# A second expert feed-forward split into 24 and 8 token tiles, with the first part routed inside the attention

## The chip, the cores and the metric

One core of one Trainium2 chip runs the kernel. The metric is device time in microseconds (us), lower is better. The engines are TensorE (PE; PEld is its weight load), VectorE (DVE), ScalarE (ACT), GpSimd (POOL) and SyncE (SP), which here only issues DMAs; a q behind the name (PEq, DVEq, SPq) is the engine's queue.

## The reference

Input x is 4 batches of 1024 tokens of 128 values, 32-bit. There are 14 experts with a hidden width of 256, and 16 heads of 8 values.

```python
x = x + 0.5 * ffn(layernorm(x))
x = x + attention(layernorm(x))        # rope on q and k, softmax over all 1024 tokens, w_out
x = x + 0.5 * ffn(layernorm(x))        # the same weights again

def ffn(x):                            # every token goes to one expert
    logits = x @ router_w
    e = argmax(logits); p = softmax(logits)[e]
    return p * (gelu(x @ w1[e] + b1[e]) @ w2[e] + b2[e])
```

## The kernel before

Tokens lie in 32 tiles of 128, eight per batch; a chunk is four tiles. The program has four stages, each a block with one hand-written stream per engine: `ffn_stage`, `project_stage`, `attention_stage`, and `ffn_stage` again. Engines wait for each other through semaphores only, and each runs its stream in order, so the order of the work is the order in which the program lists it.

**Feed-forward.** Routing goes in two halves of 16 tiles. TensorE turns the normalised tiles and multiplies them with the router; VectorE picks the expert (`choose`), TensorE sums the choices with two matmuls (`sum_choices`), VectorE makes from them the count of blocks per expert (`divide`) and each token's slot and each block's expert (`place`). POOL scatters the rows, one indirect DMA per tile, to `slots_in` in memory, where each expert owns whole blocks of 128 rows. 60 blocks follow in rounds of six (`RING`), which SP loads and stores. For block k TensorE transposes the rows (`turn`), two steps later multiplies with w1 (`up`), and four steps later with w2 (`down`); ScalarE copies the transposed rows and does gelu, and VectorE copies the block's expert's 642 columns of weights and biases from `m.wx` into a ring slot `m.wblk` (line 689) and adds b2 to the result (`keep`, line 674). VectorE loads the numbers of the experts into registers, four blocks at a time (line 679). The blocks are a loop: twelve written out, then four passes of twelve, whose waits are computed from the loop variable. POOL then gathers the rows back, an indirect DMA per tile (line 380), VectorE adds them to x with half the probability (line 390), and SP stores the output.

**Attention.** 16 groups (four batches of four groups of four heads) go through positions; a position holds, for one block of 128 keys, eight scores matmuls (S, line 1157), sixteen matmuls of the exponentials with V (V, line 1171), and up to eight matmuls (M, line 1066) of which VectorE takes the maxima (line 1107) for a later group. They are in the order `"MSMSMSMSMMSSMSMSV"`. An M or another turn takes one of four banks in rotation. ScalarE does the exponentials (line 1232). Maxima run one to two groups ahead, so positions 6 to 9 of group 14 and all of group 15 have none. There the three first batches get their output projection (`heads`: transposes, VectorE copy, line 1110; `out`: matmuls, line 1075, VectorE sum, line 1113) and, in group 15, their norm and the routing of the first half: normalised tiles (line 171), turns, copies and logits (line 237). What is left of the routing, batch 3 above all, is done at the start of the second feed-forward, ahead of its blocks.

## Time and profile before

| | |
|---|---|
| three runs, median | 1097.16 us (1095.57 to 1099.37) |
| the profiled execution | 1098.07 us, its span 1096.3 us, mean TensorE clock 0.934 |
| TensorE busy | 966.1 us, 88% of the span |
| VectorE busy | 884.6 us, 81% |
| ScalarE busy | 681.5 us, 62% |
| POOL busy | 211.1 us, 19% |
| scatters, gathers (POOL) | 64 of 1013 ns, 64 of 1005 ns |

How to read it: the span is one execution as the hardware profiler took it, from the first instruction to the last; all times on a timeline count from its start. The busy shares are averages over stages with different limits. L1107 is line 1107 of the kernel. The clock is the share of TensorE's full clock that was granted, 1.00 for 2.4 GHz and 0.50 for 1.2 GHz.

### The profile page before, as it was taken

The page shows a single profiled execution, that of the slowest core. Times are in us where ns is not written, and L with a number is a line of the kernel's source. Part 1 is how long each engine was busy: PE and PEld are TensorE (multiplying, and loading weights), DVE is VectorE, ACT ScalarE, POOL GpSimd, SP SyncE. Part 2 cuts the span into 40 slices and gives each one's busy share as a digit, 9 for nine tenths or more (in the row PEclk, how much of TensorE's full clock was granted, in tenths as well). Part 3 has the DMA queues.
Part 4 walks back from the last instruction along what each step waited for, and adds up shares of the span by engine and source line. Part 5 has one row for each costly group of instructions (what it writes and reads, how often), then busy time and mean ns, then how long its engine had stood idle before and what let it go on. Part 6 is the DMA issues. An engine that isn't in the chain of part 4 may idle for free. (4 is left out here: it accounts for less than half of the span.)

```text
span 1096.3 us, 16515 instructions
## 1 busy us (share of the span) xinstructions
PE 966.1 (88%) x5702; PEld 443.2 (40%) x5702; DVE 884.6 (81%) x1836; ACT 681.5 (62%) x1507; POOL 211.1 (19%) x274
## 2 busy tenths in 40 slices
PE   4479578799999999999999999999999998965980
PEld 3379544113333333333333333333333334444980
DVE  5657679899989989899899898989989984555772
ACT  1168437206777777777777777777777775733860
POOL 2662377400000000000000000000000000137255
PEclk9999878658999999999999999999999999986995
DMA  9944316912102012021020220201202000054544
GB/s 300 236 142 136 90 39 217 277 54 45 46 1 45 14 33 46 1 46 40 7 46 2 45 46 1 46 18 29 45 1 46 2 1 4 1 145 131 156 139 115
DMA packets 96780, 77.63 MB, mean 71 GB/s; under 512 B 14505, under 2 KB 79045, under 8 KB 96709
## 3 DMA queue, kind: packets, MB, share of 16 engines
q1 hardware_dynamic: 92613, 68.32, 23.6%
q0 software_dynamic: 4096, 8.40, 2.6%
q8 instruction: 40, 0.66, 0.2%
q14 instruction: 31, 0.25, 0.1%
HBM read 43.96 MB, written 31.06 MB: 68 GB/s over the span
## 5 line engine op out<-in xcount | busy, mean ns | idle before, releaser
L1107 DVE TENSOR_REDUCE half_maxima<-turn 128x1 f32<-128x512 f32 x1024 | 626.6, 681 | 65.2 <-PE turn L1066 65.2
L1232 ACT ACTIVATE shared<-scores 128x512 f32<-128x512 f32 x1004 | 512.1, 603 | 216.7 <-PE scores L1157 215.7
L1066 PE MATMUL turn<-k_stacks,q_stacks 96*128 96x512 bf16 x1024 | 389.2, 400 | 9.1 <-DMA k_stacks<-k_parts 6.9
L1157 PE MATMUL scores<-q_stacks,k_stacks 99*128 99x512 bf16 x1004 | 360.2, 381 | 2.3 <-ACT shared L1232 1.0
L1066 PEld LDWEIGHTS turn<-k_stacks,q_stacks 96*128 96x128 bf16 x1024 | 100.1, 98 | 252.6 <-DVE half_maxima L1107 154.8
L1157 PEld LDWEIGHTS scores<-q_stacks,k_stacks 99*128 99x128 bf16 x1004 | 97.8, 98 | 130.0 <-ACT shared L1232 72.3
L1171 PE MATMUL av<-shared,v_group 128*32 128x512 f32 x1024 | 123.1, 598 | 0.0
L1171 PE MATMUL av<-shared,rope_tables 128*32 128x512 f32 x1024 | 123.1, 598 | 0.0
L1334 POOL TENSOR_TENSOR maxima_negated<-zeros,maxima 128x32 f32<-128x32 f32 x16 | 4.0, 252 | 477.4 <-DVE maxima L1091 477.4
L380 POOL DMA_INDIRECT attn_tokens<-slots_out,slot_indices x64 | 64.3, 1005 | 74.6 <-DMA slots_out<-scratch 51.5
L263 POOL DMA_INDIRECT slots_in<-attn_tokens,slot_indices x64 | 64.8, 1013 | 66.1 <-DVE slot_indices L334 47.8
L689 DVE COPY shared<-shared 128x642 f32 x120 | 62.0, 522 | 13.0 <-DVE scratch L674 11.5
L514 ACT ACTIVATE shared<-turn,shared 128x128 f32<-128x128 f32 x160 | 50.1, 364 | 16.1 <-PE turn L584 15.0
L584 PE MATMUL turn<-shared 128*128 128x128 f32 x320 | 49.5, 278 | 0.8 <-DVE shared L689 0.8
L1171 PEld LDWEIGHTS av<-shared,rope_tables 128*32 128x32 f32 x1024 | 26.7, 109 | 55.4 <-issue 55.0
L1171 PEld LDWEIGHTS av<-shared,v_group 128*32 128x32 f32 x1024 | 26.7, 109 | 55.0 <-issue 55.0
L584 PEld LDWEIGHTS turn<-shared 128*128 128x128 f32 x320 | 42.8, 194 | 1.0 <-ACT shared L521 1.0
L596 PE MATMUL av<-shared 128*128 128x128 f32 x240 | 36.8, 275 | 0.1
L596 PE MATMUL scores<-shared 128*128 128x128 f32 x240 | 36.6, 275 | 0.0
L674 DVE TENSOR_TENSOR scratch<-av,shared 128x128 f32<-128x128 f32 x60 | 17.4, 289 | 20.6 <-PE av L596 20.1
L390 DVE SCALAR_TENSOR_TENSOR x_tokens<-attn_tokens,half_probability,x_tokens 128x128 f32<-128x128 f32 x64 | 17.9, 345 | 17.7 <-DMA attn_tokens<-slots_out,slot_indices 17.7
L596 PEld LDWEIGHTS av<-shared 128*128 128x128 f32 x240 | 31.8, 193 | 0.5 <-issue 0.5
(154 smaller groups left out, 746.2 us busy)
## 6 DMA issues: line engine op xcount, KB each, us to landing
q_stacks<-q_parts SPq DMA_DIRECT2D x16, 576.0 KB
k_stacks<-k_parts SPq DMA_DIRECT2D x48, 192.0 KB
scratch<-slots_in SPq DMA_DIRECT2D x20, 384.0 KB, 3.6
slots_out<-scratch SPq DMA_DIRECT2D x20, 384.0 KB, 2.6
q_parts<-shared SPq DMA_DIRECT2D x18, 256.0 KB, 4.3
q_parts<-attn_tokens SPq DMA_DIRECT2D x18, 256.0 KB, 5.1
slots_in<-zeros SPq DMA_DIRECT2D x2, 1920.0 KB, 12.8
shared<-in_L_ffn_w_dram SPq DMA_DIRECT2D x2, 1792.0 KB, 13.9
```

What stands on the lines that cost most here:

```text
L263: pool.indirect_dma_start(m.slots_in[h].rearrange("n p d -> (n p) d"), bass.IndirectOffsetOnAxis(m.slot_i[:, t:t + 1], 0), m.rows[:, t // ...
L380: pool.indirect_dma_start(m.rows[:, t // LT, t % LT, :], None, m.slots_out[t // HT].rearrange("n p d -> (n p) d"), bass.IndirectOffsetOnAx ...
L390: dve.scalar_tensor_tensor(out=m.x[:, b, i, :], in0=m.rows[:, b, i, :], scalar=m.half_p[:, t:t + 1], in1=m.x[:, b, i, :], op0=ALU.mult, op ...
L514: last = act.activation(m.hid[:, i, c, :], own[i][:, P * (c + 1):P * (c + 2)], ACT.Gelu, bias=m.wblk[:, i, B1 + c:B1 + c + 1])
L584: last = pe.matmul(own[i][:, P * (c + 1):P * (c + 2)], m.wblk[:, i, W1 + c * P:W1 + (c + 1) * P], m.xT[:, i, :], start=True, stop=True)
L596: last = pe.matmul(yb[i], m.hid[:, i, c, :], m.wblk[:, i, W2 + c * D:W2 + (c + 1) * D], start=(c == 0), stop=(c == FC - 1))
L689: dve.tensor_copy(m.wblk[:, n % RING, :], m.wx[:, experts[n], :]).then_inc(w_copied, 1)
L1066: last = pe.matmul(out, m.qs[0:SHIFT, uu, h, qt * P:(qt + 1) * P], m.ks[0:SHIFT, uu, h, c * HALF:(c + 1) * HALF], start=True, stop=True)
L1107: dve.tensor_reduce(m.half_maxima[:, uu % 2, j % NC, j // NC:j // NC + 1], src, AX.X, ALU.max)\
L1157: pe.matmul(bank[:, :], m.ks[0:KROWS, u, h, s * P:(s + 1) * P], m.qs[0:KROWS, u, h, c * HALF:(c + 1) * HALF], start=True, stop=True).then_ ...
L1171: last = pe.matmul(m.av[0][32 * h:32 * h + 32, :], m.vgroup[u % 2][:, s, h, at:at + 32], m.probs[:, s % 2, h, c * HALF:(c + 1) * HALF], st ...
L1232: act.activation(m.probs[:, s % 2, h, c * HALF:(c + 1) * HALF], bank[:, :], ACT.Exp, scale=SCALE).then_inc(exp_done, 1)
```

## The change

The second feed-forward becomes a part of the attention's block, in a class of its own (`LastFeedForward`), and is split in 24 tiles (batches 0 to 2) with 37 blocks and 8 tiles (batch 3) with 21 blocks, all written out. The output projection, the norm and the logits of batches 0 to 2 are put between the maxima of the groups of the batch that follows (`extras`; each entry is inserted at place 2 of its position's list, a second one at place 5). The routing of the 24 tiles is at positions 6 and 7 of group 14, their scatter on POOL in group 15. The expert weights for it are loaded over the attention's stacks as these come free. TensorE runs the 37 blocks straight behind the attention, with the projection, norm and routing of batch 3 between them; the first 20 blocks' w1 is copied by POOL, the others' by VectorE. The w2 and b2 of a block are read in place, at an address from a register, so TensorE loads the experts' numbers too. POOL scatters batch 3, gathers the 24 tiles when part one is stored and the other 8 when part two is. In the second feed-forward four banks in place of six take turns. The first feed-forward keeps its 60 blocks in two halves; its loop is written out, VectorE copies 258 columns in place of 642, and w2 and b2 are read in place as well. The cleared `slots_in` has 37 and 30 blocks in place of 30 and 30. The core of the diff:

```diff
+SPLIT = (24, 8)
+SIZES = ((6, 6, 6, 5, 5, 5, 4), (4, 6, 6, 5))
+NB = [sum(sizes) for sizes in SIZES]
+HB_IN = (max(HB, NB[0]), max(HB, NB[1]))
+POOL_COPIES, ROOTS_AT = 20, 10
+HEADS_AT, XN_AT, CHOOSE_AT = 2, 11, 15
+assert all(n >= t + E - 1 for n, t in zip(NB, SPLIT))
...
@@ -404,11 +410,15 @@
     def blocks(eng, step):
-        for k in range(2 * RING):
-            step(k, k)
-        with eng.Fori(1, BLOCKS // (2 * RING)) as it:
-            for i in range(2 * RING):
-                step(it * 2 * RING + i, i)
+        for k in range(BLOCKS):
+            step(k, k % (2 * RING))
+    def load_experts(engine, experts, pair, n):
+        _, experts[n:n + 4] = nc.values_load_multi_w_load_instructions(
+            m.block_e[0:1, 2 * RING * pair + n:2 * RING * pair + n + 4], engines=[engine], min_val=0, max_val=E - 1,
+            skip_runtime_bounds_check_because="the routing counts experts up to E and takes the least of that and E - 1")
...
-            def down(k, i):
+            experts = [None] * (2 * RING)
+            def down(k, n):
+                i, e = n % RING, experts[n]
                 pe.wait_ge(gelu_done, k + 1)
                 if late(k, 2):
                     pe.wait_ge(y_kept, k - 1)
                 for c in range(FC):
-                    last = pe.matmul(yb[i], m.hid[:, i, c, :], m.wblk[:, i, W2 + c * D:W2 + (c + 1) * D],
+                    last = pe.matmul(yb[i], m.hid[:, i, c, :], m.wx[:, e, W2 + c * D:W2 + (c + 1) * D],
...
-            def load_experts(pair, n):
-                _, experts[n:n + 4] = nc.values_load_multi_w_load_instructions(
-                    m.block_e[0:1, pair, n:n + 4], engines=[mybir.EngineType.DVE], min_val=0, max_val=E - 1,
-                    skip_runtime_bounds_check_because="the routing counts experts up to E and takes the least of that and E - 1")
+                dve.tensor_tensor(m.yblk[:, n // RING, i, :], yb[i], m.wx[:, experts[n], B2:B2 + D], ALU.add).then_inc(y_kept, 1)
             experts = [None] * (2 * RING)
             def step(k, n, full):
@@ -686,18 +639,14 @@
                 if late(k, RING):
                     dve.wait_ge(y_kept, k - RING + 1)
-                dve.tensor_copy(m.wblk[:, n % RING, :], m.wx[:, experts[n], :]).then_inc(w_copied, 1)
+                dve.tensor_copy(m.wblk[:, n % RING, 0:W2], m.wx[:, experts[n], 0:W2]).then_inc(w_copied, 1)
                 if late(k, DOWN):
...
+    def load_weights(self, sp, exp_done):
+        m = self.m
+        sp.wait_ge(exp_done, GH * NC * LT * (NG * B - 2))
+        sp.dma_start(m.up_w[:, :, 0:F], self.w1.rearrange("e p f -> p e f")).then_inc(self.experts_loaded, 16)
+        sp.wait_ge(exp_done, GH * NC * LT * (NG * B - 1))
+        for c in range(FC):
+            sp.dma_start(m.down_w[:, :, c * D:(c + 1) * D], self.w2[:, c * P:(c + 1) * P, :].rearrange("e p d -> p e d"))\
+                .then_inc(self.experts_loaded, 16)
+        sp.dma_start(m.down_w[:, :, FC * D:], self.b2.unsqueeze(0).to_broadcast([P, E, D])).then_inc(self.experts_loaded, 16)
+        sp.wait_ge(self.rt.scattered[0], 16 * SPLIT[0])
+        self.load(sp, 0)
+        self.load(sp, 1)
...
+    def sync(self, sp):
+        m, small = self.m, len(SIZES[0])
+        for n in range(len(self.rounds)):
+            across = n < small <= n + 2
+            if n + 2 < len(self.rounds) and not across:
+                sp.wait_ge(self.block_turned, self.end(n))
+                self.load(sp, n + 2)
+            self.store(sp, n)
+            if across:
+                if n + 2 == small:
+                    sp.wait_ge(self.rt.scattered[1], 16 * SPLIT[1])
+                self.load(sp, n + 2)
+        for i in range(2):
+            sp.wait_ge(self.round_stored[i], 16 * len(range(i, len(self.rounds), 2)))
+        for b in range(B):
+            for c in range(NC) if b == B - 1 else [None]:
...
+    def gpsimd(self, nc, pool, pv_done):
+        experts = [None] * (2 * RING)
+        pool.wait_ge(self.experts_loaded, 16 * (2 + FC))
+        pool.wait_ge(self.biases_copied, 1)
+        pool.wait_ge(self.rt.r, self.rt.ROUTING)
+        pool.wait_ge(pv_done, LT * NG * B + 1)
+        for k in range(POOL_COPIES):
+            if k % 4 == 0:
+                self.load_experts(nc, mybir.EngineType.Pool, experts, 0, k)
+            self.copy_weights(pool, k, experts, self.w_copied_pool)
+            if k == ROOTS_AT:
+                layer_norm_roots(pool, self.m, self.rt, B - 1)
+        for c in range(SPLIT[0] // 4, TILES // 4):
+            self.rt.scatter(pool, c)
+        rounds = 0
+        for h in range(2):
+            rounds += len(SIZES[h])
+            for i in range(2):
+                pool.wait_ge(self.round_stored[i], 16 * len(range(i, rounds, 2)))
+            for q in range(SPLIT[0] // 4) if h == 0 else range(SPLIT[0] // 4, TILES // 4):
+                self.gather(pool, q)
...
+    def scalar(self, act):
+        m, rt = self.m, self.rt
+        for h in range(2):
+            for i in range(NB[h] + self.UP):
+                k = self.first(h) + i
+                if i < NB[h]:
+                    act.wait_ge(self.block_turned, k + 1)
+                    act.activation(m.xT2[:, k % RING, :], self.own[k % 4][:, 0:P], ACT.Copy).then_inc(self.block_kept, 1)
+                if i >= self.UP:
+                    self.gelu(act, k - self.UP)
+                if h == 0 and i == HEADS_AT:
+                    for c in range(NC):
+                        act.wait_ge(self.heads_turned, c + 1)
+                        act.activation(m.pxnT[c][:, :], self.late[c], ACT.Copy).then_inc(self.heads_kept, 1)
+                if h == 0 and i == XN_AT:
+                    for c in range(NC):
+                        act.wait_ge(self.xn_turned, c + 1)
+                        act.activation(m.fxnT[:, c, :], self.late[c], ACT.Copy).then_inc(self.xn_kept, 1)
+        rt.exps(act, 1)
...
+    def tensor(self, nc, pe, exp_done):
+        m, rt = self.m, self.rt
+        experts = [None] * (2 * RING)
+        pe.wait_ge(exp_done, GH * NC * LT * NG * B)
+        for h in range(2):
+            for i in range(NB[h] + self.DOWN):
+                k = self.first(h) + i
+                if i < NB[h]:
+                    if i == 0:
+                        pe.wait_ge(rt.r, (h + 1) * rt.ROUTING)
+                    if i % 4 == 0:
+                        self.load_experts(nc, mybir.EngineType.PE, experts, h, i)
+                    n, at = self.where[k]
+                    if at == 0:
+                        pe.wait_ge(self.round_loaded[n % 2], 16 * (n // 2 + 1))
+                    if k >= 4:
+                        pe.wait_ge(self.gelu_done, k - 3)
+                    pe.transpose(self.own[k % 4][:, 0:P], m.xblk2[:, n % 2, at, :], m.ident[:, :]).then_inc(self.block_turned, 1)
+                if self.UP <= i < NB[h] + self.UP:
+                    self.up(pe, k - self.UP)
+                if i >= self.DOWN:
+                    self.down(pe, k - self.DOWN, experts[(k - self.DOWN) % len(experts)])
+                if h == 0:
+                    self.last_batch(pe, i)
+    def up(self, pe, k):
+        m, i = self.m, k % RING
+        pe.wait_ge(self.block_kept, k + 1)
+        if k < POOL_COPIES:
+            pe.wait_ge(self.w_copied_pool, k + 1)
+        else:
+            pe.wait_ge(self.w_copied, k - POOL_COPIES + 1)
+        for c in range(FC):
+            last = pe.matmul(self.own[k % 4][:, P * (c + 1):P * (c + 2)], m.wblk2[:, i, W1 + c * P:W1 + (c + 1) * P],
+                             m.xT2[:, i, :], start=True, stop=True)
+        last.then_inc(self.hidden_done, 1)
...
+    def last_batch(self, pe, i):
+        m, rt = self.m, self.rt
+        if i == HEADS_AT:
+            pe.wait_ge(self.att_turn_free, self.att_turns)
...
+        elif i == XN_AT + 2:
+            pe.wait_ge(self.xn_kept, NC)
+            for t in range(LT):
+                last = pe.matmul(rt.part_logits[1][:, t, :], m.fxnT[:, t // 4, t % 4 * P:(t % 4 + 1) * P], m.router[:, :],
+                                 start=True, stop=True)
+            last.then_inc(self.logits_done, 1)
+        elif i == CHOOSE_AT + 1:
+            rt.sum_choices(pe, 1)
+    def copy_weights(self, eng, k, experts, done):
+        if k >= RING:
+            eng.wait_ge(self.gelu_done, k - RING + 1)
+        eng.tensor_copy(self.m.wblk2[:, k % RING, :], self.m.up_w[:, experts[k % len(experts)], :]).then_inc(done, 1)
...
+    def vector(self, nc, dve, pv_done):
+        m, rt = self.m, self.rt
+        experts = [None] * (2 * RING)
+        last = self.route_last(dve)
+        dve.wait_ge(self.experts_loaded, 16 * (2 + FC))
+        dve.wait_ge(self.biases_copied, 1)
+        dve.wait_ge(pv_done, LT * NG * B + 1)
+        for h in range(2):
+            for i in range(NB[h] + self.DOWN):
+                k = self.first(h) + i
+                if i < NB[h]:
+                    if i == 0:
+                        dve.wait_ge(rt.r, (h + 1) * rt.ROUTING)
+                    if i % 4 == 0:
+                        self.load_experts(nc, mybir.EngineType.DVE, experts, h, i)
+                    if k >= POOL_COPIES:
+                        self.copy_weights(dve, k, experts, self.w_copied)
+                if i >= self.DOWN:
+                    self.keep(dve, k - self.DOWN, experts)
+                if h == 0 and HEADS_AT + 2 <= i < CHOOSE_AT:
+                    next(last, None)
+                if h == 0 and i == CHOOSE_AT:
+                    dve.wait_ge(self.logits_done, 1)
+                    rt.choose(dve, 1, 0)
+                if h == 0 and i == CHOOSE_AT + 2:
+                    rt.divide(dve, 1)
+                if h == 0 and i == CHOOSE_AT + 3:
+                    rt.place(dve, 1)
...
+    def extras(g):
+        b, first = g // NG - 1, NG * (g // NG)
         out = {p: [] for p in BODY_POS}
+        if g >= GROUPS - NG:
+            if g == first:
+                out[2], out[3] = [("heads", 0, (b, 0))], [("out", 0, (b, 0))]
+                out[4], out[5] = [("stats", 0, (b, 0, 0))], [("stats", 0, (b, 0, 2)), ("heads", 0, (b, 1))]
+                out[7], out[8], out[9] = [("out", 0, (b, 1))], [("stats", 0, (b, 1, 0))], [("stats", 0, (b, 1, 2))]
+        elif g >= NG and g - first < NC:
+            c = g - first
+            out[2], out[3] = [("heads", 0, (b, c))], [("out", 0, (b, c))]
+            out[4], out[5] = [("stats", 0, (b, c, 0))], [("stats", 0, (b, c, 2))]
+        if g >= NG and g == (first + 1 if g >= GROUPS - NG else first + 2):
+            out[2].append(("norm_step", 0, b))
+            for i, p in enumerate((4, 5, 7, 8)):
+                out[p].append(("normalise", 0, (b, 2 * i)))
+        if g >= NG and g == (first + 2 if g >= GROUPS - NG else first + 3):
+            for c in range(NC):
+                out[2 + 2 * c].append(("xn", 0, NC * b + c))
+                out[3 + 2 * c].append(("logits", 0, NC * b + c))
+        return out
+            for i, turn in enumerate(more[p]):
+                out[p].insert(2 + 3 * i, turn)
         if has_next:
...
+            def body(eng, b, u, has_next):
+                n = starts[NG * b + u]
+                for pos, turns in plans[NG * b + u].items():
+                    for turn in turns:
+                        if turn[0] == "avt" and not has_next:
+                            last.half_probability(eng, 0)
+                        turn_dve(eng, b, u, n, turn)
+                        n += len(own_turns([turn]))
+                    if NG * b + u == GROUPS - 2 and pos == LATE_POS + 2:
+                        eng.wait_ge(turn_free, FREE_FROM)
+                        rt.choose(eng, 0, 0)
+                    if NG * b + u == GROUPS - 2 and pos == LATE_POS + 3:
+                        rt.divide(eng, 0)
+                        rt.place(eng, 0)
             bodies(body)(dve)
+            last.vector(nc, dve, pv_done)
...
             bodies(body)(pool)
+            last.copy_biases(pool, exp_done)
+            for c in range(SPLIT[0] // 4):
+                rt.scatter(pool, c)
+            last.gpsimd(nc, pool, pv_done)
```

## Rows read from the trace of the kernel before

**Rows 1.** Timeline of VectorE in group 6: start us, us, what, [idle before it].

```profile
501.50 4.87 DVE L1107 TENSOR_REDUCE half_maxima<-turn 128x1 f32<-128x512 f32 x8 [0.57 <-PE turn L1066]
...
510.04 0.27 DVE L1102 STREAM_TRANSPOSE maxima_rows<-maxima_parts 128x96 bf16<-128x96 bf16 x1
...
512.41 4.88 DVE L1107 TENSOR_REDUCE half_maxima<-turn 128x1 f32<-128x512 f32 x8 [0.33 <-PE turn L1066]
```

**Rows 2.** Windows of the last stages: length, busy us (instructions) per engine, clock, DMA.

```profile
906.90:970.40 63.50, 58.78 (x410) 28.36 (x406) 30.68 (x104) 41.92 (x81) 6.26 (x8) 1.00 0.01 2
970.40:1003.40 33.00, 11.20 (x55) 9.63 (x55) 21.63 (x70) 3.85 (x8) 21.38 (x21) 0.59 0.67 193
1003.40:1066.30 62.90, 62.41 (x540) 61.75 (x540) 42.06 (x119) 50.09 (x181) 28.96 (x29) 0.97 0.48 141
1007.00:1064.00 57.00, 57.00 (x513) 57.00 (x513) 40.52 (x113) 46.38 (x172) 26.27 (x26) 1.00 0.51 149
```

**Rows 3.** Instructions of the tile block_experts: ns min/median/max (DVEq: VectorE's queue).

```profile
L679 DVEq TENSOR_LOAD <-block_experts x30: 341/346/591, 55.8 to 1059.1; - x30
```

**Rows 4.** Instructions of line 689, VectorE's copies of weights: ns min/median/max.

```profile
L689 DVEq FUSED_REGOPS  x120: 57/57/65, 56.5 to 1062.0; - x120
```

**Rows 5.** Timeline of VectorE behind the last maxima, groups 14 and 15.

```profile
908.82 1.25 DVE L1110 COPY scratch<-turn 128x512 f32<-128x512 f32 x2
...
924.76 0.87 DVE L136 BATCH_NORM_STATS2 ln_stats<-x_tokens 128x6 f32<-128x128 f32 x4
...
937.90 6.25 DVE L171 TENSOR_SCALAR attn_tokens<-x_tokens,ln_mean,ln_rstd 128x128 f32<-128x128 f32 x24
```

**Rows 6.** Windows, VectorE alone: norm step, choose, divide, place (instructions in brackets).

```profile
935.00:936.00 1.00, 0.90 (x9) 1.00 0.00 0
965.50:967.90 2.40, 2.15 (x6) 1.00 0.00 0
968.50:971.20 2.70, 2.50 (x8) 1.00 0.00 0
973.00:975.50 2.50, 2.26 (x8) 0.50 0.49 104
```

**Rows 7.** Timeline of TensorE: two maxima of group 14, an output projection, logits.

```profile
895.98 0.39 PE L1066 MATMUL turn<-k_stacks,q_stacks 96*128 96x512 bf16 x1
...
896.42 0.38 PE L1066 MATMUL turn<-k_stacks,q_stacks 96*128 96x512 bf16 x1
...
909.62 1.13 PE L1075 MATMUL turn<-w_transposed,scratch 128*128 128x128 f32 x8 [1.23 <-DVE scratch L1110]
...
950.39 0.96 PE L237 MATMUL turn<-router,shared 128*128 128x14 f32 x8
```

**Rows 8.** Timeline of TensorE: transposes of the accumulator, three products with V.

```profile
929.21 0.63 PE L1081 MATMUL turn<-identity,scratch 128*128 128x128 f32 x4 [0.81 <-ACT scratch L1223]
...
935.35 1.93 PE L1171 MATMUL av<-shared,rope_tables 128*32 128x512 f32 x16
...
939.58 1.92 PE L1171 MATMUL av<-shared,rope_tables 128*32 128x512 f32 x16
...
968.44 1.92 PE L1171 MATMUL av<-shared,rope_tables 128*32 128x512 f32 x16
```

**Rows 9.** Groups by line and form: busy us, mean ns | idle before, releasers.

```profile
L380 POOL DMA_INDIRECT attn_tokens<-slots_out,slot_indices x64 | 64.3, 1005 | 74.6 <-DMA slots_out<-scratch 51.5 <-issue 18.2 <-POOLq L417 4.9
...
L1320 POOL COPY v_group<-shared 128x256 f32<-128x256 f32 x8 | 3.4, 429 | 95.7 <-PE av L1171 95.7
```

**Rows 10.** The chain that ended last, its transfers: start us, us, what.

```profile
997.35 2.22 DMA slots_in<-attn_tokens,slot_indices
...
999.64 3.68 DMA scratch<-slots_in
...
1066.29 3.13 DMA slots_out<-scratch
...
1089.13 2.44 DMA attn_tokens<-slots_out,slot_indices
```


## Prediction before the run

> **What bounds the kernel now.** I read the profile page first (shares of each engine, the forty slices), then the chain of waits, then each stage by windows, then single positions on the timeline. Write P for the moment at which the attention's maxima of group 15 are all issued, 906.9 us in this execution. Ahead of P the attention is bound by VectorE: a position of a group is eight maxima in 4.87 us and a gap of 0.57 us, 5.45 us, in which VectorE waits for the first score of the next position because TensorE is in its products with V [rows 1]. From P to the last product there are no maxima: 63.5 us, TensorE busy 58.8 of them, ScalarE 41.9 and VectorE 30.7 [rows 2]; here lie the output projections of three batches and their routing. Then 33.0 us with TensorE busy 11.2 at a granted clock of 0.59: the last batch is routed and the first half of the rows scattered, one after the other. The sixty blocks take 62.9 us; inside, 513 matmul records (nine per block, so 57 blocks) take 57.00 us and TensorE is busy for all of it at clock 1.00, so a block costs 1.00 us and TensorE sets it. Behind the blocks, from 1066.3 to the span's end at 1096.3, stand the second half's gathers on POOL and the last store.
>
> **Start and first feed-forward (no gain, +2 us).** Seven more blocks of zeros are written; only the first scatters want them. The copy by VectorE shrinks from 642 to 258 columns, which is worth nothing, since TensorE sets the block. TensorE's queue now loads its own block numbers: 15 loads of four registers and two address computations per block, 120 in all. On VectorE's queue the same things take 0.346 us and 0.057 us [rows 3, 4], so between 0 and 15 x 0.346 + 120 x 0.057 = 12.0 us. I take 1.5 us, near the lower end: the loop before computes its waits from the loop variable on the same queue, and TensorE is still busy 57.00 of 57.00 us [rows 2], so its queue is ahead of the array. Another 0.5 us stands for the zeros (0 to 1.5).
> The Trainium skill (Runtime: NRT & Kernel Launch, Instruction fetch mechanics) puts a register load at about 200 ns per register, which would be 0.8 us for four against the 0.346 us of the row; the 25 loads on TensorE's path in both feed-forwards would then be 20 us unhidden, against 8.7 us by the row, and the second rival below would end at 1119 instead of 1107. The same section counts a taken branch out of the fetched pages as a stall and full unrolling as the cure; the row of the looped blocks shows no such stall on TensorE, so by the row unrolling gives nothing here.
>
> **The work moved into the attention (+30.9 us).** For each of batches 0 to 2, VectorE now does in the middle of groups 4 to 14, up to the moment P, what it did behind P: two head copies 1.25 us, two output sums of the same 128x512 size 1.25, statistics of eight tiles 2 x 0.85, the norm steps 0.9 (a window with seven of them and little else), eight normalised tiles 8 x 0.26 = 2.1 [rows 5, 6], two copies of turned rows 1.25, and two copies of 56 logits, which no row shows: about 0.15 each, an estimate by the short steps, of which nine take 0.90. That is 8.8 us, and 26.4 us for three batches. VectorE is the bound there, so it counts in full. Can the 0.57 us gap take it? It can if the work stands behind the fourth maximum of a position: the 0.27 us transpose does, and the next gap is 0.33 [rows 1]. But the new entries are inserted at place 2 of the list, ahead of that, so I let the gap stand. All gaps of some 48 positions with such an entry would hide 27 us, which is the lower bound: +4.
> On TensorE the entry comes behind two pairs of maximum and score, 0.44 us each; an output projection then takes 1.13 us, eight logit records 0.96 [rows 7], so the results are there 2.0 and 1.8 us into the position. The first maximum is there after 0.4 and VectorE ends its second at about 1.6; with 0.1 us to be told of the result it starves 0.45 and 0.3 us, six times each: 4.5 us. Upper bound: nothing of these turns, nor of the twelve of four transposes (0.5 us each), is covered, 6 x 1.13 + 6 x 0.96 + 12 x 0.5 = 18.5 us. I take the starving that the order gives.
>
> **From P to the last product (-17.2 us).** Without the moved work a position runs at 4.23 us (two successive products with V, where no routing lies between) [rows 8]. Ten positions are 42.3, the last product 1.9, the start 0.3. The routing of 24 tiles is put here: TensorE waits for the choice by VectorE at position 7, about 1.1 us, and for ScalarE's copy of the accumulator at 0.8, of which 0.7 counts. 46.3 us against 63.5 [rows 2]. Bounds 44.5 to 52 (each of ten positions losing the 0.8 of that wait). So the attention ends 2.0 + 30.9 - 17.2 = 15.7 us later than before.
>
> **The gap behind the attention (2.6 us in place of 33.0).** TensorE itself is ready 1.3 us after the last product (0.81 wait, 0.5 for four transposes [rows 8]). The rows must have been scattered: VectorE is free 1.9 us after P [rows 5], choice, sums and places take 2.4, 2.7 and 2.5 us at 224 columns [rows 6] and by estimate 2.95, 3.5 and 2.9 at 336, with 0.7 for the matmuls between and 0.8 to POOL's start: 12.8. Then 24 scatters, 23 x 1.31 = 30.1 us (a gather, the same instruction the other way round, is 1.005 us and 18.2 / 60 = 0.30 between [rows 9]), 2.2 to land, 3.7 for the load [rows 10]: the first block at P + 48.9, 2.6 us behind the last product at P + 46.3. The expert weights are asked for some 30 us earlier and are hidden by the attention's end.
>
> **Part one, 37 blocks (49.2 us).** 37.0 us by the block, 1.5 to fill and drain (2.9 for the sixty before, the first of them at a lower clock), and TensorE's work for the last batch between: 16 transposes 1.9, two projections 1.9, logits 1.6, sums 0.3, together 5.7 [rows 7, 8]. VectorE keeps the outputs, and while it chooses, divides and places (1.6, 1.8 and 3.1 us by estimate at 112 columns, from [rows 6]) TensorE runs out of kept outputs: 1.1 us at the choice, 2.4 at the places, 0.5 at the heads, 4.0 (0 to 8). Ten register loads: 1.0 (0 to 8). The weight copies by POOL, 0.43 us each by a copy of 256 columns [rows 9], are half of a block and cost nothing; were they slower than a block they would set its pace. Then eight scatters (10.5 us) end before part one does, and part two's first load is in time.
>
> **The tail (51.1 us).** POOL waits for part one's last store, 3.1 us and 0.7 to the first gather, then issues all 32 gathers, 31 x 1.31 = 40.6; the last lands in 2.4 [rows 9, 10]; sum and last store took 1096.3 - 1091.6 = 4.7, and 4.3 with half the bytes. Part two's 21 blocks end about 26 us behind part one, with stores, and POOL wants them only after 3.8 + 24 x 1.31 = 35 us: they are hidden, with 9 us to spare.
>
> **Sum.** Behind the last product: 2.6 + 49.2 + 51.1 = 102.9 us against 1096.3 - 970.4 = 125.9, -23.0. With +2.0, +30.9 and -17.2: -7.3 us, a span of 1089.0. The profiled execution took 1098.07, 1.8 above its span and 0.9 above the median of 1097.16; taken off the median this is 1090.
>
> **Rivals.**
> *The gaps take the moved work.* If VectorE fills half to all of its 0.57 us gaps, 13 to 27 us come off: 1063 to 1077. The shortened gap of 0.33 speaks for it, the place in the list against. Chance 0.17.
> *TensorE's queue is not ahead (slower).* Each load of block numbers stands in TensorE's order, and the address of each of two matmuls too. Unhidden in the first feed-forward and part one: 25 x 0.346 + 194 x 0.057 = 19.7 us in place of the 2.5 counted: 1107. It turns the sign once a load with its four blocks costs over 0.4 us. For it speaks that waits for ScalarE and VectorE keep the queue from running far ahead; against it the full 57.00 us. Chance 0.15.
> *The starving is full (slower).* 18.5 us in place of 4.5: 1103. Chance 0.10. Against it: four banks are in rotation.
> *Part one stalls at VectorE, or no change.* Places late by 8 us, so that the scatter of the last batch and part one end later: 1097. Chance 0.13.
>
> **How the numbers follow.** The forecast of 1090 (1083 to 1096) has 0.45. Measurement here can tell a change of 0.3%, 3.3 us. Faster: 0.38 of the forecast, 0.17 and a little of the fourth, 0.58; same: the rest of it, 0.17; slower: 0.25. From 1074, with most of the first rival, to 1106, with most of the second.
>
> **What would show it.** Position length of 5.45 plus the entry's own time in groups 4 to 13 and 4.2 us behind P; the last product near 986; the first block 2 to 4 us behind it at full clock; part one near 49 us with two stalls at blocks 16 to 21; 32 gathers in one run of POOL as the chain that ends last; the first feed-forward's sixty blocks still at 1.00 us. Wrong would make it: blocks above 1.1 us, gaps of VectorE that vanish, or a chain that ends in part two.

## The result and the profile after

| | before | after |
|---|---|---|
| median of the first four runs each | 1098.26 us | 1087.43 us (1083.38 to 1089.01) |
| ratio, 95% interval | | 0.9893 [0.9863, 0.9923] |
| in five further runs of the changed kernel | 1099.37 us | 1085.29 us, 0.9883 [0.9862, 0.9905] |
| profiled execution, its span | 1098.07, 1096.3 | 1083.38, 1081.6 |
| TensorE, VectorE, ScalarE, POOL busy | 966, 885, 682, 211 us | 964, 857, 688, 216 us |

The change makes the kernel 1.1% faster, 11 to 14 us; the forecast was 7.3. The profiled execution of after is the shortest of its four, so its stages are read beside those of a second profile (span 1084.6), called the repeat below.

Windows of after, for the stretches that the prediction cut (length, then busy us and instructions of TensorE, its weight load, VectorE, ScalarE, POOL, then clock and DMA). In order: TensorE's first maximum to P, P to the last product, from there to the first block, part one, and the rest (the tail). The last four answer to [rows 2].

```profile
202.20:933.20 731.00, 725.30 (x4040) 246.85 (x4040) 665.24 (x1190) 495.55 (x961) 37.06 (x102) 0.97 0.14 34
933.20:978.70 45.50, 43.03 (x266) 12.12 (x262) 12.60 (x31) 41.02 (x82) 24.57 (x30) 1.00 0.43 139
978.70:980.80 2.10, 0.65 (x5) 0.44 (x5) 0.61 (x3) 0.60 (x1) 1.25 (x4) 1.00 1.05 304
980.80:1031.30 50.50, 45.05 (x383) 43.07 (x383) 26.43 (x105) 34.36 (x116) 15.88 (x26) 1.00 0.32 94
1031.30:1081.60 50.30, 22.09 (x189) 21.29 (x189) 21.25 (x77) 18.98 (x65) 32.86 (x32) 0.77 0.51 139
```

The first of these stretches in the kernel before:

```profile
202.70:906.90 704.20, 701.67 (x3897) 234.95 (x3897) 639.41 (x1097) 489.15 (x961) 30.85 (x97) 0.96 0.15 35
```

The attention up to P is 26.8 us longer: VectorE is busy 25.8 us more (665.24 less 639.41) and idle 1.0 us more. That is paid back behind it: 45.5 us in place of 63.5 to the last product, 2.1 in place of 33.0 to the first block. What VectorE waits for in this stretch (us in total, times, longest), first before, then three lines of after:

```profile
DVE half_maxima L1107 <- PE turn L1066: 65.2, 120, 3.0
...
DVE half_maxima L1464 <- PE turn L1393: 61.6, 117, 1.9
DVE x_tokens L1475 <- PE turn L1412: 1.6, 6, 0.3
DVE routing L1471 <- PE turn L1406: 1.0, 6, 0.2
```

The gaps ahead of the maxima shrink by 3.6 us in all, and 2.6 us of new waits for TensorE's results come in. So nearly all of the moved work is added to the stretch.

Part of POOL's timeline in after (start us, us, what, idle before it): the last scatter, then the first, second, eighteenth and nineteenth of the 32 gathers, the twenty-second between its two neighbours, and the last.

```profile
1019.65 0.96 POOL L271 DMA_INDIRECT slots_in<-attn_tokens,slot_indices  x1 [0.30 <-issue]
1033.74 0.98 POOL L771 DMA_INDIRECT attn_tokens<-slots_out,slot_indices  x1 [13.13 <-DMA slots_out<-scratch]
1035.02 0.97 POOL L771 DMA_INDIRECT attn_tokens<-slots_out,slot_indices  x1 [0.30 <-issue]
...
1055.08 0.95 POOL L771 DMA_INDIRECT attn_tokens<-slots_out,slot_indices  x1 [0.30 <-DMA slots_out<-scratch]
1056.34 0.94 POOL L771 DMA_INDIRECT attn_tokens<-slots_out,slot_indices  x1 [0.30 <-issue]
...
1058.83 0.96 POOL L771 DMA_INDIRECT attn_tokens<-slots_out,slot_indices  x1 [0.30 <-issue]
1060.10 3.37 POOL L771 DMA_INDIRECT attn_tokens<-slots_out,slot_indices  x1 [0.30 <-issue]
1063.78 0.95 POOL L771 DMA_INDIRECT attn_tokens<-slots_out,slot_indices  x1 [0.30 <-issue]
...
1075.10 0.94 POOL L771 DMA_INDIRECT attn_tokens<-slots_out,slot_indices  x1 [0.30 <-issue]
```

From 1033.74 on POOL has no idle time but the 0.30 us between two gathers: they follow each other every 1.25 us, and one takes 3.37. The eighteenth gather is put down to a store of part two, and the chain of waits turns there into part two's blocks. This is misleading: that gather reads part one, whose stores had landed before the first gather, and its 0.30 us are those of every other. So POOL's gathers set the end here; the run with twelve gathers less (run 4) shows how far part two is behind them.

Some of what TensorE waits for in the last feed-forward of after (us in total, times, longest):

```profile
PE scores L881 <- DVE scratch L935: 3.4, 4, 1.9
PE scores L852 <- DMA shared<-slots_in: 3.4, 3, 2.0
PE turn L255 <- DVE choice L277: 1.0, 1, 1.0
...
PE scores L852 <- issue: 0.3, 1, 0.3
```

### The profile page after: what moved, and what is told of

It is laid out like the page before. It is cut to its first block, busy times and chain, and to the rows that moved or that the text cites. A ratio compares the mean times of both kernels' runs of the same rounds, so it can differ in the third digit from the quotient of the medians.

```text
span 1081.6 us, 16448 instructions
## 1 busy us (share of the span) xinstructions
PE 964.4 (89%) x5683; PEld 430.4 (40%) x5683; DVE 856.5 (79%) x1820; ACT 687.7 (64%) x1502; POOL 216.1 (20%) x295
## 4 chain that ended last, share of the span: by engine, by line
PE 59%; DVE 15%; POOL 7%; issue 3%; DMA 2%; SPq 0%; POOLq 0%; ACT 0%; DVEq 0%
PE av L1530 20%; PE turn L1393 18%; PE scores L1516 15%; DVE half_maxima L1464 10%; POOL slots_in L271 2%; POOL attn_tokens L771 1%; POOL attn_tokens L388 1%; PE scores L881 1%; PE av L881 1%; PE turn L869 1%; PE scores L869 1%; DVE routing L277 1%; DMA k_stacks<-k_parts 1%; DMA shared<-slots_in 1%; DVE attn_tokens L178 1%
## 5 line engine op out<-in xcount | busy, mean ns | idle before, releaser
L1464 DVE TENSOR_REDUCE half_maxima<-turn 128x1 f32<-128x512 f32 x1024 | 630.2, 680 | 61.7 <-PE turn L1393 61.6
L1516 PE MATMUL scores<-q_stacks,k_stacks 99*128 99x512 bf16 x992 | 355.4, 381 | 1.2
L172 POOL TENSOR_TENSOR ln_rstd<-ln_var_eps,minus_half 128x8 f32<-128x8 f32 x12 | 20.4, 1702 | 99.8 <-DVE ln_var_eps L164 99.7
L1141 PE MATMUL turn<-scratch,w_transposed 128*128 128x512 f32 x32 | 18.7, 668 | 14.4 <-DVE shared L1104 13.5
L502 ACT ACTIVATE shared<-turn,shared 128x128 f32<-128x128 f32 x80 | 25.1, 365 | 6.7 <-PE turn L557 6.6
L143 DVE BATCH_NORM_STATS2 ln_stats<-x_tokens 128x6 f32<-128x128 f32 x96 | 21.2, 278 | 4.7 <-PEq L82 4.4
L557 PE MATMUL turn<-shared 128*128 128x128 f32 x160 | 24.4, 275 | 0.0
L633 DVE TENSOR_TENSOR scratch<-av,shared 128x128 f32<-128x128 f32 x30 | 8.7, 290 | 18.6 <-PE av L571 18.1
L228 PE MATMUL scores<-identity,attn_tokens 128*128 128x128 f32 x32 | 8.6, 431 | 16.5 <-DVE attn_tokens L178 16.5
```

What stands on the lines that cost most here:

```text
L502: last = act.activation(m.hid[:, i, c, :], own[i][:, P * (c + 1):P * (c + 2)], ACT.Gelu, bias=m.wblk[:, i, B1 + c:B1 + c + 1])
L557: last = pe.matmul(own[i][:, P * (c + 1):P * (c + 2)], m.wblk[:, i, W1 + c * P:W1 + (c + 1) * P], m.xT[:, i, :], start=True, stop=True)
L1464: dve.tensor_reduce(m.half_maxima[:, uu % 2, j % NC, j // NC:j // NC + 1], src, AX.X, ALU.max)\
L1516: pe.matmul(bank[:, :], m.ks[0:KROWS, u, h, s * P:(s + 1) * P], m.qs[0:KROWS, u, h, c * HALF:(c + 1) * HALF], start=True, stop=True).then_ ...
```

## The experiments

All ratios are to the kernel before on the same chip, so versions are compared through them and their medians. Runs are in the order in which they were made.

**1. VectorE's entries late in the position** (`late_pure`).

```diff
-            for i, turn in enumerate(more[p]):
-                out[p].insert(2 + 3 * i, turn)
+            own = [turn for turn in more[p] if turn[0] in OWN]
+            for i, turn in enumerate(own):
+                out[p].insert(2 + 3 * i, turn)
+            out[p] += [turn for turn in more[p] if turn[0] not in OWN]
```

> Statistics, norm steps and normalised tiles (VectorE alone, no turn of a bank) go to the end of their position's list, behind the eighth maximum. If the gap of 0.57 us at the product with V can take work that stands behind the fourth maximum, 12 pairs of statistics, 12 pairs of tiles and 3 norm steps cost almost nothing there: 10 to 13 us faster than the changed kernel, about 1076. If VectorE is simply full, wherever an entry stands: within 3 us of it, about 1087.

Measured: 1075.84 us, 0.979 [0.9768, 0.9812]; 11.6 us under the changed kernel's median. From the first maximum to P it takes 721.3 us in place of 731.0, with VectorE as busy as in after (665.55); its waits ahead of maxima are 51.3 us in place of 61.6. So the work takes VectorE as long as before, and the gap takes part of it at the end of the list and not at place 2. Two successive positions of VectorE's timeline in after, the first with two statistics, and the start of the second:

```profile
451.40 1.29 DVE L1464 TENSOR_REDUCE half_maxima<-turn 128x1 f32<-128x512 f32 x2 [0.51 <-PE turn L1393]
452.61 0.48 DVE L143 BATCH_NORM_STATS2 ln_stats<-x_tokens 128x6 f32<-128x128 f32 x2
453.01 3.66 DVE L1464 TENSOR_REDUCE half_maxima<-turn 128x1 f32<-128x512 f32 x6
457.15 1.29 DVE L1464 TENSOR_REDUCE half_maxima<-turn 128x1 f32<-128x512 f32 x2 [0.49 <-PE turn L1393]
```

and the same work in this run:

```profile
453.50 4.87 DVE L1466 TENSOR_REDUCE half_maxima<-turn 128x1 f32<-128x512 f32 x8 [0.51 <-PE turn L1395]
458.29 0.47 DVE L143 BATCH_NORM_STATS2 ln_stats<-x_tokens 128x6 f32<-128x128 f32 x2
458.94 3.68 DVE L1466 TENSOR_REDUCE half_maxima<-turn 128x1 f32<-128x512 f32 x6 [0.18 <-PE turn L1395]
```

In after the gap stays at 0.5 us; here it is 0.18 and the position is 5.44 us long (453.50 to 458.94) in place of 5.75 (451.40 to 457.15).

**2. All entries late** (`late_all`): in addition, those that take a bank are inserted at place 6 in place of 2. Runs 7 and 8 start from this kernel.

> As the run before, and the entries that take a bank (heads, output, tiles, logits) stand at place 6 in place of 2. TensorE is then further ahead of VectorE, so the 2.6 us of starving in the profile of the changed kernel go: 2 to 3 us faster than with the VectorE entries alone. The gap itself doesn't shrink through an entry that takes a bank, since the four banks are in rotation. If the starving comes from something else than the place, the two runs agree within 1 us; if these entries too fill the gap, another 6 us or more come off.

Measured: 1075.59 us, 0.9796 [0.9775, 0.9818], the same as run 1; the 2 to 3 us did not come. VectorE's waits for output and logits (1.6 and 1.0 us in after and in run 1) are gone, but its waits ahead of maxima are 2.8 us longer, run 1 first:

```profile
DVE half_maxima L1466 <- PE turn L1395: 51.3, 102, 2.6
...
DVE half_maxima L1466 <- PE turn L1395: 54.1, 100, 2.2
```

So the starving (VectorE's waits for these results) did come from the place, and as much waiting came back in the gaps. The stretch to P is 1.3 us shorter (720.0 in place of 721.3), with VectorE busy 1.9 us less, which no run here explains.

**3. VectorE copies all weights of the last feed-forward** (`pool0`). POOL's roots for the last norm, which stood among its copies, now stand by themselves.

```diff
-POOL_COPIES, ROOTS_AT = 20, 10
+POOL_COPIES, ROOTS_AT = 0, 10
```

> VectorE copies the w1 of all blocks of the last feed-forward, POOL none. VectorE's row of one such copy is 0.30 us, a block is 1.00 us and its sum 0.29 us, so twenty copies more fit between the blocks; only in the bursts of the last batch's norm and routing do they come on top. If POOL's copies are worth only what VectorE's bursts leave: 1 to 3 us slower than the changed kernel, about 1089. If the gain hangs on POOL: 6 us or more slower, about 1094. If they are worth nothing: within 1 us.

Measured: 1087.73 us, 0.9896 [0.9874, 0.9918], against 0.9893 and 0.9883 of the changed kernel. POOL's twenty copies are worth nothing that can be told here. TensorE waits 3.7 us for VectorE's copies in part one of this run, in place of the 3.2 us for kept outputs in after, and part one takes 52.7 us against 50.5 in after and 52.1 in the repeat (run 5).

**4. Twelve gathers less** (`drop12`): it leaves out the gathers of the last two of every four tiles of part one (`if h == 0 and t % 4 >= 2: continue`).

> Leaves out 12 of the 24 gathers of part one (half of the tiles of batches 0 to 2 keep old rows). If POOL's chain of 32 gathers sets the end and part two is hidden with some 5 us to spare, the end moves by those 5 us only, and then part two's last store sets it: 4 to 6 us faster than the changed kernel, about 1082. If the gathers alone set it: 12 times 1.25, 15 us, about 1072. If part two sets the end already: no change.

Measured: 1083.73 us, 0.9866 [0.9845, 0.9886], 3.7 us under the changed kernel's first median and 1.6 under that of run 5, and not 15. The intervals overlap, so the time alone tells only that the 15 us don't come. The profile shows why: POOL now waits 10.33 us for part two's last store.

```profile
1050.76 0.94 POOL L773 DMA_INDIRECT attn_tokens<-slots_out,slot_indices  x1 [0.30 <-issue]
1062.03 5.29 POOL L773 DMA_INDIRECT attn_tokens<-slots_out,slot_indices  x1 [10.33 <-DMA slots_out<-scratch]
1067.62 0.95 POOL L773 DMA_INDIRECT attn_tokens<-slots_out,slot_indices  x1 [0.30 <-issue]
```

That store's gather starts 2.7 us behind the last keep of part two (1059.35 here). In after that keep ends at 1056.39, so its 25th gather (the first of part two) could have started at 1059.1, and started at 1066.28: part two is hidden with 7.2 us to spare, and POOL's gathers set the end. Of the 7.2 us one gather of run 4, 5.29 us long in place of 0.95, takes 4.3 back (see run 7).

**5. The changed kernel again** (`after_again`).

> The changed kernel once more, for the same runs of the kernel before and a second profile: 0.989 of the time before, about 1087. The profile at hand is of its shortest execution, 4 us under its own median; if that lies ahead of the attention (its clock there), the second profile has the same stages from the first maximum on, within 1 us each.

Measured: 1085.29 us, 0.9883 [0.9862, 0.9905], span 1084.6. The expectation held up to the last product (first maximum 202.7, attention 0.4 us longer). It missed in part one: 52.1 us in place of 50.5. Windows of 1 us of the repeat (length, TensorE busy and matmul records, clock, DMA):

```profile
1010.00:1011.00 1.00, 0.75 (x7) 1.00 0.00 0
1011.00:1012.00 1.00, 0.00 (x0) 1.00 0.00 0
1012.00:1013.00 1.00, 0.36 (x2) 0.88 0.06 25
1013.00:1014.00 1.00, 1.00 (x7) 0.50 0.11 41
1014.00:1015.00 1.00, 1.00 (x6) 0.50 0.17 66
1015.00:1016.00 1.00, 1.00 (x7) 0.50 0.93 284
1016.00:1017.00 1.00, 1.00 (x10) 0.92 0.86 254
1017.00:1018.00 1.00, 1.00 (x11) 1.00 0.91 284
```

TensorE stood 1.88 us while VectorE placed the last batch, and then ran at 0.50 (1.2 GHz) for 3.4 us: six or seven matmul records in 1 us, where the window behind them at 1.00 (2.4 GHz) has eleven. I estimate the loss from these rows at 1.2 us (13 records too few in the three full windows) to 1.7 us (half of 3.4). The same wait stands in the first profile, where the clock stayed at 1.00. Eight profiles have a stall of 1.9 to 2.2 us there (the first and runs 1 to 7), and four of them show the low clock behind it: the repeat and runs 2, 3 and 7. What decides it no run here shows.

**6. The first feed-forward with copied w2** (`ffn1_copy`): `m.wblk[:, i, W2...]` in place of `m.wx[:, e, W2...]`, VectorE's copy with all 642 columns, TensorE's loads left out.

> The changed kernel with w2 and b2 of the first feed-forward copied by VectorE again (642 columns in place of 258, from the slot), so TensorE loads no block numbers there. If TensorE's queue is ahead of the array, its sixty blocks stay at 1.00 us and the time within 1 us of the changed kernel. If the 15 loads and 120 address computations cost the 1.5 us that the prediction gave them: 1.5 faster. If they are not hidden: 8 to 12 faster.

Measured: 1085.85 us, 0.9883 [0.9867, 0.9899], equal to the changed kernel. The intervals, some 2 us to either side, exclude 8 to 12 us of cost, but not the 1.5. From first block to last the first feed-forward takes 62.6 us here, 62.8 to 64.4 in nine profiles with the loads (63.1 in after) and 63.7 before. So most of the 12.0 us that TensorE's loads and addresses would cost is hidden. They are these, in after:

```profile
L419 PEldq TENSOR_LOAD <-block_experts x15: 327/334/515, 55.9 to 117.4; - x15
L571 PEldq FUSED_REGOPS  x120: 46/53/60, 65.7 to 125.1; - x120
```

The numbers are ns (min/median/max), and the rows answer to [rows 3, 4].

**7. Sums between the blocks of part two** (`early_sum`, on the kernel of run 2).

```diff
+                if h == 1 and i in (10, 15, 20, 24):
+                    dve.wait_ge(self.halved, 3)
+                    self.combine(dve, (10, 15, 20, 24).index(i))
-        for q in range(NC * B):
+        for q in range(4, NC * B):
```

> On the version with the entries late in the position (about 1075.6). VectorE adds the first four gathered chunks between the blocks of part two, not in one row of 20 behind the last block. In the profiles one gather of POOL takes 3.4 to 5.3 us in place of 0.95, and ends 0.8 us behind that row of VectorE. If the row holds POOL up, that gather is as short as the others and the end comes 2.4 to 3 us sooner, about 1073. If the output's stores hold it up, which start in the same microseconds: no change, or the long gather moves with the stores.

Measured: 1072.7 us, 0.9762 [0.9748, 0.9776], 2.9 us under run 2. The long gather is gone: none of the 32 takes over 1.1 us, though the output's stores still start in the middle of them, at 1053.89. The stores, four of the sums and a gather begun beside both, in this run:

```profile
1053.89 17.08 SPq L757 DMA_DIRECT2D out_dram<-x_tokens  x5
...
1054.51 1.14 DVE L1017 SCALAR_TENSOR_TENSOR x_tokens<-attn_tokens,half_probability,x_tokens 128x128 f32<-128x128 f32 x4 [1.33 <-DMA attn_tokens<-slots_out,slot_indices]
...
1055.19 1.01 POOL L771 DMA_INDIRECT attn_tokens<-slots_out,slot_indices  x1 [0.30 <-issue]
```

So the stores alone hold nothing up; without VectorE's long row there is no long gather. The row and the first store in after:

```profile
1057.31 5.34 DVE L1010 SCALAR_TENSOR_TENSOR x_tokens<-attn_tokens,half_probability,x_tokens 128x128 f32<-128x128 f32 x20
...
1059.59 19.58 SPq L757 DMA_DIRECT2D out_dram<-x_tokens  x5
```

The row ends at 1062.65 and the long gather at 1063.47, 0.82 us behind it; in run 4 the row ends at 1066.50 and the gather at 1067.32, 0.82 again. All eight profiles with such a row (the first and runs 1 to 6 and 8) have one long gather, and it ends 0.81 to 0.83 us behind the row. What is left open is whether the row is enough. Gathers that began in its first 2 us (1057.59 and 1058.83 in after) took 0.94 and 0.96 us, and in all eight the long gather starts within 0.6 us of the issue of the output's first store, which waits for the first eight sums of the row. No run has the row without the stores. The Trainium skill (SBUF — State Buffer, 🔬 SBUF: two separate sides) says that GpSimd can't write the descriptors of its DMAs while certain operations of VectorE hold a port that the two share, and puts the release some 115 ns behind VectorE's end. The trace agrees in kind, as the long gather ends with the row; the early gathers it leaves open, and the moment of release it doesn't show, since a gather's record takes 0.95 us even undisturbed.

**8. The last batch's routing in pieces** (`spread`, on the kernel of run 2). `choose`, `divide` and `place` become generators with a `yield` after two to five steps, and VectorE takes one piece per block; statistics and normalised tiles likewise. POOL copies four blocks more, and the norm's turns and the choice come one block later.

```diff
-POOL_COPIES, ROOTS_AT = 20, 10
-HEADS_AT, XN_AT, CHOOSE_AT = 2, 11, 15
+POOL_COPIES, ROOTS_AT = 24, 10
+HEADS_AT, XN_AT, CHOOSE_AT = 2, 12, 16
...
+                if h == 0 and i >= CHOOSE_AT:
+                    next(route, None)
```

> On the version with the entries late in the position (about 1075.6). The norm and routing of the last batch stand in pieces of two to three steps between VectorE's sums of blocks 4 to 23, one block later than before, and POOL copies four blocks more. TensorE's waits for VectorE's kept outputs and for the choice in part one are 4.4 us in the profile of the changed kernel; if the end follows part one's end through POOL's chain of gathers, 3 to 4 us go: about 1072. If the later scatter of the last batch delays part two by more than its 5 us to spare, no gain or a loss.

Measured: 1070.92 us, 0.9744 [0.973, 0.9757], 4.7 us under run 2. Part one takes 48.1 us in place of 52.0 (run 2, whose profile has a stretch of low clock as in run 5). TensorE's waits for VectorE there are 0.5 us, and a new one of 0.8 us for ScalarE has come in:

```profile
PE scores L887 <- ACT shared L812: 0.8, 1, 0.8
...
PE turn L256 <- DVE choice L278: 0.3, 1, 0.3
PE av L887 <- DVE scratch L941: 0.2, 1, 0.2
```

The end follows: the last gather ends at 1064.74 in place of 1068.13.

**9. Both** (`both`), and **10.** the last four tiles added one by one (`both_tail`), and **11.** both without POOL's copies (`both_pool0`).

> Late entries, the last batch's routing in pieces and the first four chunks added between the blocks of part two, together. If each gain stands by itself, since all lie on the one chain from the last maximum to the last gather: 1070.9 less the 2.6 us of the long gather, about 1068, a ratio of 0.972. If the two share a cause (both shorten what stands behind part one): about 1070.

> As the run before, and each of the last four tiles is added when its own gather has landed, not when all four have. The last sums take 1.14 us behind the last landing; one takes 0.35, so 0.8 us less, about 1067, below what the times can tell apart; the profile shows it. If the landings come together: no change.

> As the version with everything together, but VectorE copies the w1 of all blocks. In blocks 4 to 23 it then has 0.30 for the copy, 0.29 for the sum and about 0.55 for a piece of the last batch, 1.14 us against 1.00 of a block: 2 to 3 us slower than with POOL's copies, about 1070.5, so that POOL's copies are worth something once nothing else stalls TensorE there. If VectorE still has the room: within 1 us.

Measured: 1068.5 us, 0.9735 [0.9719, 0.9751]; 1069.07 us, 0.9727 [0.9711, 0.9744]; 1070.34 us, 0.9747 [0.9731, 0.9763]. Run 9 is 2.65% faster than the kernel before. By the medians the gains of 7 and 8 nearly add up (7.1 us under run 2, where 2.9 and 4.7 make 7.6), and its profile has neither a long gather nor the stalls. By the ratios run 9 is only 0.0009, 1 us, ahead of run 8, and their intervals overlap; so the sum is likely and not settled. In run 10 the sum behind the last landing takes 0.35 us in place of 1.14, which the times can't tell. In run 11 part one is 48.4 us long in place of 47.0, with 1.6 us of TensorE's waits for VectorE's copies; the intervals of 9 and 11 overlap, so that POOL's copies pay there is likely, and not settled either.

## Why the prediction held, and where its terms missed

The time (1087.4 and 1085.3 against 1090) came by the steps named. The gain was forecast too small, 7.3 us where 11 to 14 were measured: most terms were off to the same side, part one alone to the other. By the first profile, whose span is 7.4 us under the 1089.0 forecast:

| step | forecast | measured |
|---|---|---|
| up to the first maximum | +2.0 | -0.5 (202.7 to 202.2; repeat 202.7) |
| work moved into the attention | +30.9 | +26.8 |
| P to the last product | 46.3 | 45.5 |
| last product to first block | 2.6 | 2.1 |
| part one | 49.2 | 50.5 (repeat 52.1) |
| tail | 51.1 | 50.3 (repeat 51.0) |

*Start and first feed-forward.* The +2.0 us don't show in the first profile or the repeat. They aren't refuted either: there is one profile of the kernel before, and in nine profiles of versions with the same start the first maximum lies between 203.0 and 205.7. The first block comes 1.7 us later (62.49 in place of 60.80), where 0.5 was counted for the zeros. The term of 1.5 us for TensorE's loads can't be told from nothing (run 6). The Trainium skill (Runtime: NRT & Kernel Launch, Instruction fetch mechanics) gives its 200 ns per register for reads over an uncached path, and the loads here read on-chip memory: they took 334 ns for four registers, and by run 6 neither price is paid in full on the path. The second rival, a queue that is not ahead, fell with this: in part one too TensorE stood only 0.3 us for nothing that the profile shows, where 1.0 was counted for the loads.

*The work moved.* VectorE's own time is 25.8 us against 26.4. The starving was 2.6 us (six waits for output sums, six for logits), not 4.5; and behind a position with an entry the next gap is 0.49 in place of 0.57, which the prediction held still. The main claim, that the gap takes next to nothing because of the entries' place in the list, is shown by run 1: with them at the list's end, 11.6 us come off, 9.7 of them ahead of P by the profiles. That the fourth maximum is the border was argued, not shown; the runs have entries behind the second and behind the eighth, and [rows 1] a transpose behind the fifth. The first rival was thus false of this kernel and, with somewhat less than its 13 us, true of a neighbour of it. The third, 18.5 us of starving, fell.

*P to the last product, and the gap behind it.* Both are within 0.8 us: TensorE's step is 4.23 us again. The wait for the choice was 0.40 us (at 937.91) against 1.1, and the one for ScalarE's copy, of which 0.7 was counted, did not come. The weights were there in time.

*Part one.* The two stalls are where they were forecast, behind the choice (0.97 us against 1.1) and behind the places (1.88 against 2.4). Not forecast were waits of 0.44 and 0.93 us behind the norm steps and the normalised tiles; none came at the heads, where 0.5 was counted. Together the waits came out about as counted: 4.7 us with the 0.3 above and 0.2 at the end, against 4.0 and 1.0. So the 1.3 us too many of the first profile lie in TensorE's own work and in filling and draining, 45.8 us where 44.2 were counted; which of them, the rows don't tell. What the working missed altogether is the clock: the stall at the places is followed by 3.4 us at 1.2 GHz in four of eight profiles (run 5), 1.2 to 1.7 us more by the estimate there. That is most of what lies between the first profile and the repeat behind the attention.

*The tail.* POOL's 32 gathers in one run are what ends last, as POOL's timeline and run 4 show; the chain view leads into part two. The first gather came 2.45 us behind the last store's issue (1031.29), not 3.8, and their step is 1.25, not 1.31; that the tail is only 0.8 us under the forecast is partly luck, since one gather of 3.37 us, which the forecast did not have, took 2.4 of this back. Part two had 7.2 us to spare (run 4), and without the long gather it would have had 4.8, not 9: the gathers came sooner, and part two's last store landed some 27.8 us behind part one (1059.1 less 1031.3), not 26, with a wait of 2.0 us for its second load.

*The fourth rival* (part one stalls at VectorE, no change) named a real cost with the wrong size: undoing those stalls is worth 4.7 us (run 8), and no stall beyond those counted came that would have cancelled the gain.

## What to carry to other kernels

Work that is moved under a bound engine costs its full time unless it stands where that engine waits: look in the timeline for the instruction behind which the gap opens, and put work of that engine alone there. A burst of one engine between the steps of a pipeline costs the stall and, in half of the profiles here, a stretch of lower clock behind it, so hand it out in pieces shorter than a step. Where a run of POOL's gathers sets the end, what counts is when it can start, and that no long row of VectorE's sums runs beside it while the output is being stored.

## What the runs showed of the hardware

Beside a row of 20 of VectorE's sums (5.34 us), with the output's stores begun inside it, one gather of POOL took until 0.8 us behind the row's end, 3.37 us in place of 0.95; beside four sums at a time (1.14 us) gathers took at most 1.07 us, with the same stores under way (run 7). A wait of TensorE of 1.88 us was followed by 3.4 us at clock 0.50 in the repeat, and by none in the first profile of the same kernel.
